# Finishing each node tile of a graph network inside the gather phase, in order of edge count

### What is the reference?

```python
x = x + gnn(layernorm(x), edge_index=stack([src, dst]))   # 6250 nodes, 100000 edges, 256 channels
x = x + ffn(layernorm(x))                                 # 6 experts, 2 for each node

def gnn(x, ...):
    dst, src = edge_index                                 # dst is random, src is sorted
    h = x @ W_in + b_in
    deg = maximum(segment_sum(ones, dst), 1)
    for l in range(3):
        agg = segment_sum(h[src], dst) / deg
        h = relu(agg @ W_agg[l] + h @ W_self[l] + b_hid[l])
    return h @ W_out + b_out
```

### Which lines change?

Tiles are ranked by their number of edges, fewest first, with a small product in the sort. The sums `acc` are then kept by rank, and since the small tiles come first, the turns of rank f all lie in steps 0 to f. So step f + 1 finishes the tile of rank f between its own turns: VectorE has a part after each of turns 1, 2, 3, 5, 8, 10 and 15, TensorE transposes after turn 5 and multiplies after turn 12, SyncE stores the tile before turn 3 of a later step. The next layer's rows go to a second buffer in HBM. In the last layer the same parts add x and b_out and take the statistics of each tile; `acc` is cleared by VectorE instead of GpSimd, and the relu is VectorE's instead of ScalarE's. The router's weights have a semaphore of their own and come early. In the sort, 464 columns instead of 448 go through TensorE and 320 are scattered; one of the two low one-hots is built by ScalarE as relu(b - b*|place - lane|), two operations a column, and ScalarE clears `acc` only after that.

```diff
-PE_COLS = 448
+PE_COLS = 464
...
+            act.wait_ge(p_ready, 1)
+
+            def low_gap_of(b, at):
+                act.activation(low_gap[b % 4], iota_h[:, 0:P], ACT.Abs, bias=pos_lo[:, at], scale=-1.0)\
+                    .then_inc(gap_ready, 1)
+
+            act.sem_inc(low_b_ready, 4)
+            low_gap_of(0, bass.ds(0, 1))
+            with act.Fori(0, PE_COLS // PERM) as i:
+                for b in range(PERM):
+                    at = bass.ds(i * PERM + b, 1)
+                    act.wait_ge(low_b_ready, i * PERM + (b + 2))
+                    low_gap_of(b + 1, bass.ds(i * PERM + (b + 1), 1))
+                    act.wait_ge(gap_ready, i * PERM + (b + 1))
+                    act.wait_ge(p_used, i * PERM + (b + 1))
+                    act.activation(p_lo[:, b, 1], low_gap[b % 4], ACT.Relu, bias=part_b[:, at],
+                                   scale=minus_b[:, at]).then_inc(low_b_ready, 1)
+
             act.copy(acc[:, :], zeros[:, 0:1].to_broadcast([P, NT * AW])).then_inc(acc_zeroed, BODIES)
...
-                        for part, value in enumerate((part_a, part_b)):
-                            nc.vector.tensor_scalar(p_lo[:, b, part], iota_h[:, 0:P], pos_lo[:, at],
-                                                    value[:, at], ALU.is_equal, ALU.mult)
+                        nc.vector.tensor_scalar(p_lo[:, b, 0], iota_h[:, 0:P], pos_lo[:, at],
+                                                part_a[:, at], ALU.is_equal, ALU.mult)
...
+            def store_tile(l, f):
+                to = tile_of(f)
+                sp.wait_ge(tile_g_evac, l * NT + f + (CREDIT + 1))
+                sp.dma_start(g_tiles[1 - l][:, bass.ds(to, 1), :], tile_io3).then_inc(tile_stored, 16)
...
+            for l in range(LAYERS):
+
+                go(pool, tile_stored, 16 * (l * NT + 1))
...
+            def turn_tile(n):
+                pe.wait_ge(tile_u_ready, n + 1)
+                pe.wait_ge(tile_h_ready, CREDIT + n)
+                for k in range(KC):
+                    ins = pe.transpose(banks[6][:, k * P:(k + 1) * P], tile_u[:, k * P:(k + 1) * P],
+                                       ident[:, :])
+                ins.then_inc(tile_turned, 1)
+
+            def tile_products(l, n):
+                pe.wait_ge(tile_h_ready, CREDIT + n + 1)
+                pe.wait_ge(tile_g_evac, CREDIT + n)
+                for k in range(KC):
+                    ins = pe.matmul(banks[7][:, 0:C], tile_h3[:, k],
+                                    wg[:, bass.ds(l * (KC * C) + (KC * C + k * C), C)],
+                                    start=(k == 0), stop=(k == KC - 1))
+                ins.then_inc(tile_g_done, 1)
...
+                def tile_degree(f, n):
+                    nc.vector.tensor_scalar(deg[:, 0:1], acc[:, bass.ds(f * AW + C, 1)], 1.0, None,
+                                            ALU.max).then_inc(deg_step, 1)
+
+                def tile_inverse(f, n):
+                    dve.wait_ge(deg_step, n * 2 + 1)
+                    nc.vector.reciprocal(deg[:, 1:2], deg[:, 0:1]).then_inc(deg_step, 1)
+
+                def tile_rows(f, n):
+                    dve.wait_ge(deg_step, n * 2 + 2)
+                    dve.wait_ge(self_evac, CREDIT + n + 1)
+                    nc.vector.scalar_tensor_tensor(tile_u, acc[:, bass.ds(f * AW, C)], deg[:, 1:2],
+                                                   tile_u, ALU.mult, ALU.add).then_inc(tile_u_ready, 1)
+
+                def tile_cleared(f, n):
+                    go(dve, tile_u_ready, n + 1)
+                    if not last:
+                        nc.vector.tensor_copy(acc[:, bass.ds(f * AW, AW)],
+                                              zeros[:, 0:1].to_broadcast([P, AW])).then_inc(acc_zeroed, 1)
+
+                def tile_relu(f, n):
+                    dve.wait_ge(tile_turned, n + 1)
+                    for k in range(KC):
+                        ins = nc.vector.tensor_scalar(tile_h3[:, k], banks[6][:, k * P:(k + 1) * P],
+                                                      bias_hid[:, bass.ds(l * KC + k, 1)], 0.0,
+                                                      ALU.add, ALU.max)
+                    ins.then_inc(tile_h_ready, 1)
+
+                def tile_of(f):
+                    return nc.values_load(
+                        order[0:1, bass.ds(f, 1)], engines=(mybir.EngineType.DVE,), min_val=0,
+                        max_val=NT - 1, skip_runtime_bounds_check_because="tiles are numbered below this")
+
+                def tile_kept(f, n):
+                    if not last:
+                        to = tile_of(f)
+                        go(dve, tile_h_ready, CREDIT + n + 1)
+                        nc.vector.tensor_copy(hT_all[:, bass.ds(to * C, C)], tile_h_t)\
+                            .then_inc(h_kept, 1)
+
+                def tile_out(f, n):
+                    if not last:
+                        dve.wait_ge(tile_g_done, n + 1)
+                        dve.wait_ge(h_kept, n + (CREDIT + BODIES + 1))
+                        dve.wait_ge(tile_stored, n * 16 + 16)
+                        nc.vector.tensor_copy(tile_io, banks[7][:, 0:C]).then_inc(tile_g_evac, 1)
+                        return
+                    row = bass.ds(tile_of(f) * C, C)
+                    dve.wait_ge(tile_g_done, n + 1)
+                    dve.wait_ge(x_reloaded, f * 16 + 16)
+                    nc.vector.tensor_tensor(selfp[:, row], tile_io, banks[7][:, 0:C], ALU.add)\
+                        .then_inc(tile_g_evac, 1)
+                    dve.wait_ge(tile_g_evac, CREDIT + n + 1)
+                    nc.vector.tensor_tensor(selfp[:, row], selfp[:, row], bout_t, ALU.add)\
+                        .then_inc(biased, 1)
+
+                def tile_stats(f, n):
+                    tile = tile_of(f)
+                    dve.wait_ge(biased, f + 1)
...
+                    nc.vector.bn_stats(row_stat, selfp[:, bass.ds(tile * C, C)]).then_inc(stat_ready, 1)
...
+                    nc.vector.bn_aggr(row_mv, row_stat).then_inc(stat_ready, 1)
...
+                    nc.vector.tensor_copy(mv[:, bass.ds(tile * 2, 2)], row_mv).then_inc(stat_ready, 1)
+
+                PARTS = {1: tile_degree, 2: tile_inverse, 3: tile_rows, 5: tile_cleared, 8: tile_relu,
+                         10: tile_kept, 15: tile_out}
```

More of the change, by code:

```diff
@@ L93, in gnn_moe @@
             r_w1, r_b1, r_w2, r_b2, e_w1, e_b1, e_w2, e_b2, e_w3, e_b3, out):
-    g_dram = nc.dram_tensor("g_rows", [NT * P, C], F32, kind="Internal").ap()
-    g_tiles = g_dram.rearrange("(t p) c -> p t c", p=P)
+    g_dram = [nc.dram_tensor(f"g_rows{h}", [NT * P, C], F32, kind="Internal").ap() for h in range(2)]
+    g_tiles = [v.rearrange("(t p) c -> p t c", p=P) for v in g_dram]
     rec_dram = nc.dram_tensor("records", [P * SLOTS + P * COLS, 1], I32, kind="Internal").ap()
@@ L133, in gnn_moe @@
         eps_t = sb("eps_t", [P, 1])
-        rdeg = sb("rdeg", [P, NT])
+        order = sb("order", [P, NT], I32)
         mv = sb("mv", [P, NT * 2])
@@ L157, in gnn_moe @@
         win3 = win[:, :].rearrange("p (k c) -> p k c", k=KC)
+        row_stat, deg, row_mv = nmr[:, 0:6], nmr[:, 6:8], nmr[:, 8:10]
+        tile_u, tile_h_t = (win[:, r * C:(r + 1) * C] for r in range(2))
+        tile_h3 = tile_h_t.rearrange("p (k c) -> p k c", k=KC)
+        tile_io, bout_t = (wg[:, r * C:(r + 1) * C] for r in range(2))
+        tile_io3 = tile_io.rearrange("p (t c) -> p t c", c=C)
+        key_col, tile_no, rank_col = (rank_cols[0:NT, r:r + 1] for r in range(3))
         mv3 = mv[:, :].rearrange("p (t c) -> p t c", c=2)
@@ L186, in gnn_moe @@
         iota_h = gath[:, 2 * BODY * C:2 * BODY * C + IW // 2].bitcast(F16)
-        lower = onehot[:, BODY * C:BODY * C + P]
-        lower_eq = onehot[:, BODY * C + P:BODY * C + P + NT]
+        before = onehot[:, BODY * C:BODY * C + P]
+        not_after = onehot[:, BODY * C + P:BODY * C + P + NT]
+        key_diag = gath[0:NT, 2 * BODY * C + IW // 2:2 * BODY * C + IW // 2 + P]
+        tile_at_rank = gath[0:NT, 2 * BODY * C + IW // 2 + P:2 * BODY * C + IW // 2 + P + NT]
+        assert 2 * BODY * C + IW // 2 + P + NT <= RING * AW
         ones = onehot[:, BODY * C + P + NT:BODY * C + 2 * P + NT]
@@ L211, in gnn_moe @@
                            for r in range(2))
+        minus_b = dec_c[:, 0:PE_COLS]
+        low_gap = [dec_c[:, PE_COLS + r * (P // 2):PE_COLS + (r + 1) * (P // 2)].bitcast(F16) for r in range(4)]
         dec_d = dec_a
@@ L360, in gnn_moe @@
         self_evac = sem("self_evac")
-        bias_ready = sem("bias_ready")
         deg_step = sem("deg_step")
+        keys_wide = sem("keys_wide")
+        ranks_wide = sem("ranks_wide")
+        order_ready = sem("order_ready")
+        tile_u_ready = sem("tile_u_ready")
+        tile_turned = sem("tile_turned")
+        tile_h_ready = sem("tile_h_ready")
+        tile_g_done = sem("tile_g_done")
+        tile_g_evac = sem("tile_g_evac")
+        tile_stored = sem("tile_stored")
+        biased = sem("biased")
```

(142 more changed lines are left out.)

187 lines of the change are left out of this document (59 added, 128 removed).

### What did one profiled run look like?

The page is one execution under the profiler, slowest core; times in us unless marked ns, Lnnn a source line. Parts: engine busy times, 40 slices in busy tenths (PEclk is TensorE's granted clock), DMA queues, the critical chain, the costliest instruction groups (busy, mean ns, idle before and its releaser), DMA issues.

```text
span 4275.2 us, 95608 instructions
## 1 busy us (share of the span) xinstructions
PE 3246.4 (76%) x12066; PEld 1875.8 (44%) x12067; DVE 2418.5 (57%) x5888; ACT 447.9 (10%) x664; POOL 2876.5 (67%) x2978
## 2 busy tenths in 40 slices
PE   5799987777777778777777777777777777777994
PEld 3653333333333345333333334433333333456993
DVE  9279985444444455445444445444554454567666
ACT  0620000000000002000000001100000000122552
POOL 0777877777777764777777775577777777305662
PEclk8899998888878888878888888888888888888997
DMA  2100013333333333333333333333333333421226
GB/s 92 44 18 0 0 35 106 106 105 106 105 106 105 106 90 111 106 105 105 105 106 105 106 105 94 108 105 106 105 106 105 106 105 106 138 86 39 90 92 216
DMA packets 204604, 404.24 MB, mean 95 GB/s; under 512 B 57904, under 2 KB 122160, under 8 KB 204400
## 3 DMA queue, kind: packets, MB, share of 16 engines
q0 software_dynamic: 133344, 335.11, 27.3%
q1 hardware_dynamic: 64672, 60.88, 4.4%
q10 hardware_dynamic: 6384, 6.42, 0.4%
HBM read 355.91 MB, written 46.32 MB: 94 GB/s over the span
## 4 chain that ended last, share of the span: by engine, by line
DMA 47%; PE 13%; POOL 13%; issue 13%; ACTq 8%; DVE 4%; SPq 1%; POOLq 0%; DVEq 0%; ACT 0%
DMA gath<-g_rows,tables 45%; POOL records L609 9%; ACTq L811 7%; PE bank L1206 4%; POOL gath L622 4%; PE bank L973 2%; PE bank L1217 2%; PE bank L1090 1%; DVE selfp L1303 1%; DMA hT_all<-expert_rows 1%; ACTq L813 1%; PE bank L961 1%; PE bank L1137 1%; PE bank L1194 1%; PE bank L1179 0%
## 5 line engine op out<-in xcount | busy, mean ns | idle before, releaser
L622 POOL DMA_INDIRECT gath<-g_rows,tables x2346 | 2218.5, 946 | 718.4 <-ACTq L814 650.9
L1090 PE MATMUL bank<-gath,onehot 128*128 x4998 | 1994.2, 503 | 794.1 <-SPq L477 482.6
L1090 PEld LDWEIGHTS bank<-gath,onehot 128*128 128x128 f32 x4998 | 943.2, 227 | 1821.1 <-issue 1790.0
L1487 DVE TENSOR_TENSOR acc<-acc,bank 128x257 f32 x2499 | 1053.8, 422 | 968.3 <-PE bank L1090 737.9
L1468 DVE TENSOR_TENSOR onehot<-bank,tables 128x1152 f32<-128x1152 f32 (+1 forms) x294 | 379.6, 1291 | 522.7 <-PE bank L1090 410.9
L609 POOL DMA_INDIRECT records<-selfp x336 | 388.3, 1156 | 202.1 <-issue 105.9
L801 ACT COPY misc<-hT_all 128x256 f32<-128x256 f32 x147 | 58.6, 404 | 2834.0 <-DMA gath<-g_rows,tables 1558.5
L1017 PE MATMUL bank<-selfp 128*128 128x512 f16 (+1 forms) x1792 | 348.5, 333 | 2.8 <-DVE selfp L1378 2.8
L1376 DVE TENSOR_SCALAR selfp<-gath,selfp,tables 128x128 f16<-128x128 f16 x896 | 245.2, 325 | 2.1 <-PE bank L1017 1.9
L1017 PEld LDWEIGHTS bank<-selfp 128*128 128x128 f16 x1792 | 142.0, 98 | 209.0 <-DVE selfp L1378 141.1
L1098 PE MATMUL bank<-ws,misc 128*128 (+1 forms) x588 | 211.8, 498 | 0.0
(11 more groups left out here) (264 smaller groups left out, 1472.9 us busy)
## 6 DMA issues: line engine op xcount, KB each, us to landing
gath<-g_rows,tables POOLq DMA_INDIRECT x2346
g_rows<-gath SPq DMA_DIRECT2D x21, 896.0 KB, 4.1
hT_all<-expert_rows SPq DMA_DIRECT2D x14, 896.0 KB, 12.1
acc<-in_x SPq DMA_DIRECT2D x7, 896.0 KB, 11.1
misc<-in_x SPq DMA_DIRECT2D x7, 896.0 KB, 5.1
features<-gath SPq DMA_DIRECT2D x7, 896.0 KB, 4.1
out_rows<-selfp ACTq DMA_DIRECT2D x7, 896.0 KB, 9.3
records<-selfp POOLq DMA_INDIRECT x336
```

Source lines behind the costliest of these rows:

```text
L622: pool.indirect_dma_start(gath3[:, j % RING, 0:C], None, g_dram, bass.IndirectOffsetOnAxis(ap=slot_src[:, j:j + 1], axis=0))\
L1090: pe.matmul(banks[bank_of(b)][:, 0:AW], onehot3[:, b], gath[:, bass.ds(place, AW)], start=True, stop=True).then_inc(summed, 1)
L1487: nc.vector.tensor_tensor(acc[:, row], acc[:, row], banks[bank_of(b)][:, 0:AW], ALU.add)\
```

### What were the times without the change?

| what | value |
|---|---|
| time, median of three | 4275.3 us |
| the profiled execution: its time, its span | 4276.98 us, 4275.2 us |
| busy share of the span: TensorE, VectorE, ScalarE, GpSimd | 76%, 57%, 10%, 67% |
| mean granted TensorE clock | 0.859 |
| ScalarE copy of 128x256, mean (L801) | 404 ns |
| store of seven tiles to `g_rows`, issue to landing | 4.1 us |
| the chain that ended last: gather DMA, edge scatter on GpSimd | 45%, 9% |

### What was predicted before the run?

GpSimd's issue was taken to set the gather's pace, 1.26 us a slot, near 20 us a step of 17 turns. Finish phases, sort and gathers summed as 4275 - 182 - 15 + 37 = 4115 us, range 4065 to 4185.

### What happened to the run time?

New time over old: 0.9499, so faster.

The changed kernel took 4061.5 us (median of four runs, 4060.01 to 4066.99) beside 4276.67 us for the kernel before on the same chip: a ratio of 0.9499, 95% interval 0.9483 to 0.9516.

The account below looks back on a forecast made before the run.

Parts of the forecast that it names:

- finish phases: Between the gathers, 62, 62 and 94 us without gather starts: work moves into gather steps, 36 us stay, 182 us go.
- three gathers: GpSimd keeps the pace; layers one and two nearly hold, VectorE stretches the last layer's steps 0.6 us; 37 us on all.
- sort: Scatter and TensorE's products end together; 16 scatters less are 19 us, ScalarE may become the limit; 15 us taken.
- the last tile's chain: At each layer's end: about twenty operations of some 0.4 us, plus store or norm's scales of about 4 us; 12 us estimated.
- the 16 scatters that went: In the sort: sixteen scatters less at 1.16 us each save 19 us.
- a new limit: In the sort: ScalarE's two dependent operations a column, with acc's late clearing behind them, may become it; 15 us taken.

### Why was the prediction right in kind and wrong in size?

**The main cause.** The kernel is 216 us faster because the finish of 48 of 49 tiles in each layer now runs while GpSimd issues gathers, which it does every 1.25 us in either kernel. The time between the last gather issue of a layer and the first of the next fell from 72.0 to 13.4 us and from 71.8 to 14.3 us, and from the last layer's last issue to the second norm from 99.9 to 27.4 us: 188.6 us of the 216. Another 39 us come from the sort, where ScalarE took one of VectorE's three one-hots of each column. With the sort put back as it was the kernel took 4106.45 us beside 4274.74 us, so ranking the tiles and finishing them inside the gather give 168.3 us by themselves.

**The terms.** In us, from the spans of the two kernels, once counted to GpSimd's last issue of a layer and once to VectorE's last add:

| term | predicted | to the last issue | to the last add |
|---|---|---|---|
| finish phases | -182 | -188.6 | -201.0 |
| three gathers | +37 | +7.2 | +19.4 |
| sort | -15 | -39.0 | -39.0 |
| after the second norm | none | +4.5 | +4.5 |
| sum | -160 | -216 | -216 |

**Right in kind, and close partly by luck: what the finish phases are worth.** The prediction took three phases of 62, 62 and 94 us, left an estimated 12 us of each for the last tile (its degree, rows, transposes, relu and products, one after another, and the store), and came to 182 us. From the last add on, the phases were 65.4, 65.2 and 93.2 us, and 6.7, 7.7 and 8.5 us of them stay: the last tile's chain was priced some 4 us too high in each layer, and the phases gave 201 us. The 188.6 us between the issues lie nearer to the forecast only because the stretches after the last issue also hold the gather's own last turns, 6.5 to 6.7 us in the first two layers, as before, and 18.9 us in the third, where it was 6.7 us.

**Wrong in size: 37 us for slower gathers.** The prediction saw that GpSimd paces the gather. It gave VectorE about 2.5 us a step of new work, over 2 us more in the last layer, and expected the first two layers nearly to hold and VectorE to stretch the last layer's steps by 0.6 us. The kind was right. VectorE's busy time rose by 1.7 us a step in the second gather (480.4 to 565.9 us over 49 steps) and by 2.2 us in the third (480.2 to 587.1 us). To VectorE's last add the first two gathers grew by 0.8 us together and the third by 18.6 us, 0.38 us a step. The size was not: 19.4 us against 37, and between GpSimd's issues only 7.2 us, as the ring of 17 slots let GpSimd run ahead of VectorE. In the first two layers VectorE's new work goes into time in which it waited for TensorE, and TensorE for slots that had not landed (63.5 us in 400 of the second gather before, 67.0 us after). Even with 43.3 us in 400 of extra statistics on VectorE, 2.2 us a step, these two gathers did not grow (978.4 and 977.0 us from first to last issue), while the third grew by another 22.3 us.

**Wrong: 15 us for the sort.** The prediction said that the scatter and TensorE's columns end together. It then priced only the 16 scatters that went, 19 us, and took off 4 us because ScalarE's two operations a column might become a new limit. This is the step that failed: it named the one-hot that leaves VectorE, but gave its effect on the two chains no term. The sort gave 39.0 us. The columns' limit was VectorE: its three one-hots set a column at 0.778 us, 348 us for 448 columns, with TensorE's weight loads waiting 141.1 us for them, and the scatter ended with it. With two one-hots on VectorE and one on ScalarE a column takes 0.669 us. The four combinations show it by the time of the first gather issue:

| | 448 columns | 464 columns |
|---|---|---|
| both low one-hots on VectorE | 608.6 us | 620.5 us |
| one of them on ScalarE | 557.6 us | 567.9 us |

ScalarE's one-hot is worth 51 to 53 us; sending 16 columns more through TensorE costs 10 to 12 us either way. The gain needed the other chain to shorten as well, and it did, unforeseen: the issue of a scatter fell from 1.25 to 1.01 us once VectorE had one of its one-hots less. At 448 columns the last of the 336 scatters then started at 544.1 us instead of 595.9 us.

ScalarE's price could have been had. The Trainium skill, "ScalarE: Activation LUTs", section "What ACT_TABLE_LOAD costs", gives 280 ns plus 0.833 ns an element for an operation whose bias is taken by pointer, some 93 ns more for a second such operand, and an overlap of about 93 ns between operations that follow each other; for 128 elements that is an estimate of 387 and 480 ns, and 0.68 us for the pair. This case's trace agrees: 387 and 479 ns, and a pair every 0.675 us.

**The sum.** By the issues the gathers were taken 30 us too slow, the sort 24 us and the finish phases 7 us; the 4.5 us after the norm, for which there was no term, went the other way. That makes 56 us between the forecast and the span of 4059.2 us, and 53.5 us to the time of 4061.5 us, which lies 2.3 us above it. All three terms erred towards the slower side, and the range, which reached 50 us below the middle, missed by 3.5 us.

### What carries over to other kernels?

Where one engine's issue paces a long phase, look for the engine that waits for it and follow the waits back: idle time that ends in the pacing engine is room, as far as it reaches, and a serial phase behind the loop can be cut into pieces of one step each and put there. To do it, order the work so that each step completes something; here ranking the tiles by their edges does that. When two chains end together, price a change by what it does to each of them, and try the parts singly: here the kernel with half of the sort's change (ScalarE's one-hot, without the 16 extra columns) started its gather 10.3 us earlier than the whole. And measure a stretch to the last work in it, not to the last issue: a ring between two engines can hide that the one behind is falling back, here 12 us of it.

### What did the runs show of the hardware?

GpSimd's issue of an indirect DMA was longer the more one-hots VectorE made beside it. Groups by line of the scatter, 300 to 520 us, first the kernel before:

```profile
L609 POOL DMA_INDIRECT records<-selfp x142 | 178.1, 1254 | 44.4 <-issue 44.4
```

and the kernel after:

```profile
L623 POOL DMA_INDIRECT records<-selfp x167 | 169.3, 1014 | 52.2 <-issue 52.2
```

The 0.3 us between issues are the same. With both low one-hots put back on VectorE the issue took 1252 ns again, at 448 and at 464 columns alike, and with one on ScalarE 1014 ns at either. From 130 to 240 us, before the one-hots begin and with VectorE busy for 2.7 and 2.1 us of 110, the same scatters took 965 ns in the kernel before and 959 ns in the kernel after:

```profile
L609 POOL DMA_INDIRECT records<-selfp x87 | 83.9, 965 | 26.5 <-issue 26.5
L623 POOL DMA_INDIRECT records<-selfp x88 | 84.4, 959 | 26.8 <-issue 26.8
```

The gather's issue, with VectorE's f32 adds beside it, is 947 ns, but it is another transfer, so that the two are not to be compared directly. The Trainium skill, "GPSIMD Engine Reference", section "Specifications", says that GpSimd shares its interfaces to SBUF with VectorE and meets contention there from some kinds of VectorE's instructions. The runs agree with that as far as they go; that this is the cause was not tried by itself, and ScalarE's new work came with VectorE's relief in each of them.

ScalarE's operations that follow each other overlap: the timeline of the kernel after shows the two of a column, 0.48 and 0.39 us long, in 0.675 us, and TensorE's weight loads waiting for them later on.

```profile
515.24 0.48 ACT L800 ACTIVATE selfp<-selfp,tables 128x128 f16<-128x128 f16 x1
515.62 0.39 ACT L788 ACTIVATE selfp<-gath,selfp 128x128 f16<-128x128 f16 x1
...
515.91 0.48 ACT L800 ACTIVATE selfp<-selfp,tables 128x128 f16<-128x128 f16 x1
...
522.53 0.51 PEld L1028 LDWEIGHTS bank<-selfp 128*128 128x128 f16 x4 [0.16 <-ACT selfp L800]
```

With the 13.3 us in which TensorE's weight loads wait for ScalarE in the whole stage, and 1.5 us in which ScalarE waits for TensorE, this points to ScalarE's pair as what sets the column towards the end of this stage, by a little.
